# Values' product in the keys' transpose bank, key transposes ahead of the key and query block, one score mask moved forward

**Trace summary.** How to read it: one execution, slowest core, us unless ns; L and a number is a source line. 1 busy time by engine, 2 the same in 40 slices (tenths; PEclk the granted TensorE clock), 3 DMA queues, 4 the chain that set the end, 5 groups by cost and what they waited for, 6 DMA issues and landing times. The chain is left out here.

```text
span 398.5 us, 10545 instructions
## 1 busy us (share of the span) xinstructions
PE 372.2 (93%) x3489; PEld 265.7 (67%) x3489; DVE 297.6 (75%) x933; ACT 164.6 (41%) x396; POOL 277.4 (70%) x418
## 2 busy tenths in 40 slices
PE   8999899999999999999999999999889999989972
PEld 3575677777777777767777766777665756746751
DVE  2656777888878888888898787887555658799871
ACT  3172344454355344345534522524346544522310
POOL 5135857776667776677775677778869889486475
PEclk9999999999999999999999999999899999999998
DMA  7992691300210120031411003003000131019630
GB/s 235 334 272 66 176 322 37 77 19 15 45 39 19 27 65 16 16 67 37 152 35 47 16 19 78 13 17 80 15 16 27 52 120 54 0 57 312 198 137 15
DMA packets 38076, 33.32 MB, mean 84 GB/s; under 512 B 4425, under 2 KB 37224, under 8 KB 38024
## 3 DMA queue, kind: packets, MB, share of 16 engines
q1 hardware_dynamic: 35432, 28.68, 25.2%
q0 software_dynamic: 1456, 3.37, 2.9%
q10 hardware_dynamic: 1136, 0.60, 0.6%
HBM read 15.58 MB, written 13.78 MB: 74 GB/s over the span
## 5 line engine op out<-in xcount | busy, mean ns | idle before, releaser
L1519 POOL TENSOR_TENSOR s_t<-s_t,causal 128x512 f32<-128x512 f32 x64 | 80.9, 1286 | 22.9 <-ACT s_t L864 22.9
L487 PE MATMUL bank<-h1t,w_qkv 128*128 128x512 f32 x112 | 55.4, 617 | 1.9 <-DVE x L1099 1.9
L1511 POOL TENSOR_TENSOR state_wide<-state,own_pair 128x256 f32<-128x256 f32 x28 | 17.2, 613 | 35.1 <-DVE state L1089 33.0
L1135 DVE TENSOR_TENSOR s_t<-sbank,causal 128x512 f32<-128x512 f32 x64 | 40.8, 679 | 0.0
L546 PE MATMUL bank<-s_t,vp 128*32 128x128 f32 x1024 | 35.6, 280 | 3.0 <-DVE s_t L1135 1.0
L864 ACT ACTIVATE s_t<-sbank 128x512 f32<-128x512 f32 x64 | 34.2, 588 | 9.1 <-PE sbank L508 9.0
L494 PE MATMUL bank<-w_qkv,h1t 128*128 128x256 f32 x128 | 35.9, 403 | 2.2 <-DVE arena L1055 2.1
L508 PE MATMUL sbank<-arena 32*128 32x256 f32 x512 | 37.3, 406 | 0.0
L1099 DVE TENSOR_TENSOR x<-bank,x 128x256 f32<-128x256 f32 x32 | 13.6, 425 | 29.3 <-PE bank L625 29.2
L718 PE MATMUL sbank<-h1t,w 128*128 128x512 f32 x72 | 33.1, 598 | 1.9 <-DVE block_hot L1395 1.4
L625 PE MATMUL bank<-w_out,attn_t 128*128 128x256 f32 x128 | 33.3, 383 | 0.0
(11 more groups left out here) (215 smaller groups left out, 844.0 us busy)
## 6 DMA issues: line engine op xcount, KB each, us to landing
rden_t<-rden SPq DMA_DIRECT2D x64, 64.0 KB
rows<-x SPq DMA_DIRECT2D x32, 128.0 KB, 1.7
x<-in_x SPq DMA_DIRECT2D x7, 512.0 KB, 7.4
out<-x SPq DMA_DIRECT2D x7, 512.0 KB, 4.8
we<-in_we SPq DMA_DIRECT2D x1, 2048.0 KB
rows<-empty SPq DMA_DIRECT2D x1, 1419.0 KB, 6.3
rows<-empty SPq DMA_DIRECT2D x1, 1408.0 KB, 7.5
xmask<-in_mask POOLq DMA_DIRECT2D x2, 616.0 KB, 6.5
```

Source lines behind the costliest of these rows:

```text
L487: mm = pe.matmul(dst[:, :], w_qkv[:, ch, cb * P:(cb + 1) * P], h1t[:, g % 3, ch, :], start=(ch == 0), stop=(ch == CH - 1))
L1135: dve.tensor_tensor(s_t[:, r, :, :], sbank[r][:, :].rearrange("p (s q) -> p s q", s=4), causal[:, :].unsqueeze(1).to_broadcast([P, 4, P]), ...
L1519: pool.tensor_tensor(s_t[:, r, :, :], s_t[:, r, :, :], causal[:, :].unsqueeze(1).to_broadcast([P, 4, P]), ALU.mult)\
```

**Timings so far.**

| what | value |
|---|---|
| time, median of 3 runs | 399.58 us (399.4 to 399.86) |
| profiled execution, its own time | 400.33 us |
| its span | 398.5 us |
| PE busy | 372.2 us, 93% |
| PEld busy | 265.7 us, 67% |
| DVE busy | 297.6 us, 75% |
| ACT busy | 164.6 us, 41% |
| POOL busy | 277.4 us, 70% |
| PE busy from 33 to 284 us | 244.94 of 251.00 us, granted clock 1.00 |

**Reference program.**

```python
q = jax.nn.relu(q) + FEATURE_EPS
k = jax.nn.relu(k) + FEATURE_EPS
kv = jnp.cumsum(jnp.einsum('bhld,bhle->bhlde', k, v), axis=2)
k_cum = jnp.cumsum(k, axis=2)
num = jnp.einsum('bhld,bhlde->bhle', q, kv)
den = jnp.maximum(jnp.einsum('bhld,bhld->bhl', q, k_cum)[..., None], DEN_EPS)
out = num / den
...
return out @ out_w.T + out_b
```

**Patch.** The values' product goes into the second half of bank 2 (bank 0 only for tile 0). It no longer waits for the eviction of the key and query block, but for the copy of the transposed keys out of bank 2. The keys' transposes stand ahead of the block and wait for the eviction of the values before; the denominators wait for the values' eviction too. The block no longer waits for the values' eviction, and the output product waits for the block's eviction. VectorE masks the third row of scores at the start of the step, ahead of the residual addition, and the fourth where both were.

```diff
+        def v_place(t):
+            return bank[2][:, D:2 * D] if t else bank[0][:, 0:D]
...
             def values(t):
                 wait(pe, h1t_ready, t + 1)
                 for ch in range(CH):
-                    mm = pe.matmul(bank[0][:, 0:D], h1t[:, (t // GT) % 3, ch, tok(t)], w_qkv[:, ch, 2 * D:3 * D],
+                    mm = pe.matmul(v_place(t), h1t[:, (t // GT) % 3, ch, tok(t)], w_qkv[:, ch, 2 * D:3 * D],
                                    start=(ch == 0), stop=(ch == CH - 1))
...
                 wait(pe, ktok_ready, GT * g + 1)
+                wait(pe, v_ready, GT * g + 2)
                 for ch in range(CH):
                     for j in range(GT):
                         mm = pe.matmul(bank[2][32 * j:32 * j + 32, D:D + P], to_heads[:, ch, :],
...
-                if g < NG:
-                    wait(pe, x1_ready, i - 1)
-                    wait(pe, v_ready, i + 1)
-                    qk_block(g, i % GT, bank[0])
-                if i > NT:
-                    gate_products(pe, i - NT - 1, 0)
                 if is_tile(K):
                     wait(pe, qk_ready, 4 * (K // GT) + 2)
                     wait(pe, ktok_ready, K)
                     wait(pe, den_ready, -(-K // GT))
+                    wait(pe, v_ready, K + 1)
                     for ch in range(CH):
                         mm = transpose(bank[2][:, ch * P:(ch + 1) * P], kt((K // GT) % 2, ch)[:, tok(K)])
                     mm.then_inc(ktr_done, 1)
+                if g < NG:
+                    wait(pe, x1_ready, i - 1)
+                    qk_block(g, i % GT, bank[0])
+                if i > NT:
+                    gate_products(pe, i - NT - 1, 0)
...
                 if is_tile(V):
-                    wait(pe, qk_ready, min(4 * NG, 4 * g + i % GT + 1))
-                    wait(pe, x1_ready, i - 1)
+
+                    wait(pe, ktok_ready, K + 1)
                     values(V)
...
                     wait(pe, attn_ready, M + 1)
-                    if is_tile(V):
-                        wait(pe, v_ready, V + 1)
+                    wait(pe, qk_ready, min(4 * NG, 4 * g + i % GT + 1))
                     for ch in range(CH):
                         mm = pe.matmul(bank[0][:, 0:D], attn_t[:, M % 2, ch, :], w_out[:, ch, :],
...
-                dve.tensor_tensor(v_of, heads(bank[0][:, 0:D]), heads(b_v[:, :]), ALU.add).then_inc(v_ready, 1)
+                dve.tensor_tensor(v_of, heads(v_place(t)), heads(b_v[:, :]), ALU.add).then_inc(v_ready, 1)
...
+            def mask_scores(t, lo, hi):
+                for r in range(lo, hi):
+                    wait(dve, s_done, t + 1)
+                    wait(dve, num_done, t)
+                    dve.tensor_tensor(s_t[:, r, :, :], sbank[r][:, :].rearrange("p (s q) -> p s q", s=4),
+                                      causal[:, :].unsqueeze(1).to_broadcast([P, 4, P]), ALU.mult)\
+                        .then_inc(s_masked, 1)
...
+                if is_tile(M):
+                    mask_scores(M, 2, 3)
                 if is_tile(X1):
                     wait(dve, out_done, X1 + 1)
...
                 if is_tile(M):
-                    for r in range(2, RG):
...
+                    mask_scores(M, 3, RG)
```

**Estimate beforehand.** TensorE was taken to bound the attention stage. About 24 steps at 0.15 plus 0.03 us (4.3 us) and four early steps (1.6 us) gave 5.9 of 399.58 us: 393.7 us forecast, range 391.0 to 397.5.

**Effect.** Run time went down by 1.6%.

The changed kernel takes 393.69 us (392.67 to 394.46 in 4 runs), the kernel before in the same comparison 399.72 us (399.40 to 400.13). The ratio is 0.9843, 95% interval 0.9818 to 0.9867: faster by 6.0 us.

A forecast was written before the change was run, and what follows sets the result against it.

The forecast's parts named there:

- The wait: Attention steps with a key and query block: values' product waits for the block's eviction; removing it wins 0.15 us per step.
- The transposes ahead of the block: Placed where the block waited for the residual addition, they were expected to win some 0.03 us per step.
- the early part: First attention steps, without cross attention scores in the gap: TensorE stands 0.41 us; four steps at some 0.4 give 1.6 us.
- The step that failed: Forward mask on VectorE: shortens the path from the block's eviction to the numerators, which was said not to hold TensorE up.
- The way to the other side: Mask at step start delays the residual addition by 0.5 us: block 0.3 us later in 28 steps, 402.1 us; slower's chance 0.10.

**Why the prediction was right or wrong.**

The kernel became faster by 6.0 us, from 399.72 to 393.69 us, and 393.7 us had been forecast with a range of 391.0 to 397.5. The time came out as said; some of the terms did not, and that the two figures lie 0.01 us apart is luck: in the traces 6.65 us were won in the attention stage by tile 26, where the terms of the forecast add up to 5.9, and what lies outside that stretch moved the time as well.

**The main cause.** Before the change the values' product shared a bank with the key and query block and had to wait for VectorE's eviction of it, in 28 steps. TensorE was the limit, so the wait cost time; with the values in another bank it is gone, and the kernel takes 6.0 us less. That the gain hangs on this wait is shown: with that one wait put back into the changed kernel a plain step (tile 12 to tile 13, 8.26 us before) went from 8.01 to 8.37 us and the kernel took 405.98 us. But taking the wait away is not enough: the other bank by itself took 398.76 us, and won 2.56 of the 6.65 us. The rest needs the new order of the transposes and the forward mask together.

**The size of the terms.** The wait had been read as 0.15 us per step, from the idle time of the weights' loads; the starts of the products in a plain step give 0.22 us (0.57 to 0.40 us from the scores to the values, 0.96 to 0.91 us from the values to the next product). The transposes ahead of the block were expected to cover 0.03 us of the wait for the residual addition; it was 0.13 us, because the block took 1.72 instead of 1.82 us, which the busy time alone did not tell. Both gains have a part in which the first weights are loaded ahead of time: the values' loads now begin at 151.29 us, 0.07 us before their product, where loads and product both began at 156.14 before. The Trainium skill, page "TensorE: Matmul & The Clock Gate", section "Step-by-step: what each phase is for", says that TensorE pulls weight loads ahead of products in flight; these two rows agree with it.

**A cost that was left out.** The output product waits for `attn_t`, the attention's quotient, which VectorE makes; the forecast had no term for that. Now the output product starts 0.06 us after the end of `attn_t` (139.20 to 139.26) and takes 0.97 instead of 0.87 us, and so in twelve of the 25 tiles from 2 to 26. Net, a plain step gains 0.22 + 0.13 - 0.10 = 0.25 us, where 0.18 had been put down; over the 24 steps from tile 2 to tile 26 it was 4.90 us (4.3 forecast), for not every step is a plain one. In the early part it was 1.75 us (1.6 forecast, from four steps at 0.4 us), but only three steps had the wait of 0.41 us on which that term rests, and each won more: the values followed the transposes ahead of them by 0.78 or 0.79 us before and by 0.22 us after. The two errors nearly cancel.

In every fourth step, where VectorE also multiplies keys' sums and queries, much or almost all is given back: these six steps gain 0.03 to 0.16 us each. Timelines of PE and of DVE in the changed kernel, at the end of the step from tile 13 to tile 14:

```profile
154.89 0.33 PE L479 MATMUL bank<-ident,prob 128*77 128x128 f32 x1
155.38 1.13 PE L629 MATMUL bank<-w_out,attn_t 128*128 128x256 f32 x4
...
153.19 1.79 DVE L1079 TENSOR_TENSOR arena<-arena 128x512 f32<-128x512 f32 x2
154.91 0.41 DVE L1181 TENSOR_TENSOR attn_t<-bank,rden_t 128x256 f32<-128x256 f32 x1
```

The output product starts 0.49 us after the transpose ahead of it, behind `attn_t` at 155.32; before it was 0.17 us (159.73 to 159.90). That step takes 8.11 us against 8.14.

**The step that failed.** The prediction said that VectorE's path from the block's eviction to the numerators "did not hold TensorE up", and so counted the earlier mask (one of VectorE's two, moved ahead of the residual addition) as a side benefit. That was true of the kernel before and false of the changed one. With the values' bank and the new order but both masks behind the eviction, the numerators stood 0.82 instead of 0.54 us behind the product with the state, waiting for masked scores, and the kernel took 400.25 us, ratio 0.9992 (0.9963 to 1.0022). The mask is not a gain either: alone it took 403.84 us, against 400.12 us for the kernel before. Nor do the parts add up: the bank alone took 398.76 us, bank and mask 398.38 us, bank and order 400.25 us, all three 393.69 us, where the kernel before took 399.7 to 400.4. In the attention stage up to tile 26 the traces say the same: 2.56, 1.64, 1.70 and 6.65 us won. The new order brings the numerators nearer to the block's eviction, since the transposes no longer lie between them (they start 3.79 us after the block's product, 4.33 us before the change), and only the forward mask makes room for that.

**The way to the other side** was a mask that delays the residual addition. It did not happen in a plain step, where 0.25 us of VectorE's idle time were left. It did in the steps after a splitting of the biases: there the block waited up to 0.85 us (0.47 before in the same step), and three such steps took 8.89, 8.75 and 8.71 us against 8.71, 8.60 and 8.71 before. Holding the mask back there took the wait to 0.25 us but put 0.66 us before the numerators; the three steps took 8.72, 8.44 and 8.71 us, and the kernel 393.51 us in one run, which can't be told from 393.69.

**What stays open.** The profiled spans differ by 8.2 us and the medians by 6.0. By tile 26 the traces are 6.83 us apart, by the last tile 9.45: the step from tile 29 to tile 30 took 8.56 us before and 7.01 after, and in the trace before the granted clock fell there to 0.62 (286.5 to 291.0 us). With the mask alone that step took 7.01 us too, and with bank and mask 8.52, so its 1.55 us can't be put down to the change. The last stretch takes 1.25 us of that back; the granted clock was 0.94 from 335 us to the end after, and 0.98 from 345 us to the end before. An execution's time exceeds its span by 2.66 to 2.89 us in the four runs of the changed kernel and by 1.83 us in the profiled run before; why, no trace here shows.

**What to carry to other kernels.**

When two products share a bank, look at what ends the second one's wait; if it is an eviction of the first, another bank frees TensorE, but the work that ran during that wait then needs another place, and whatever was hidden behind it comes nearer. Before moving work, follow the next chain down to its slack: here masks that had room in the old order were late in the new one, and three edits gave 1.6% together where the bank alone gave 0.5% and the mask alone lost 0.9% (the new order alone was not run). In a pipelined engine measure waits by the distances between starts; idle times understated this one by a third.

**What the runs showed of the hardware.**

VectorE's products of keys' sums and queries, two of 128x512 from and to SBUF, took 1.44 us in the step before and 1.79 us in the same step after, which is the whole length of the wait that was left there and more. In the changed kernel they start at 153.19, while GpSimd adds a bias to x from 153.09 for 0.74 us; before, GpSimd's addition began 0.45 us ahead of them (157.58 and 158.03). The Trainium skill, page "SBUF — State Buffer", section "Who interferes with whom", says that a VectorE instruction with two SBUF inputs contends with a GpSimd instruction that reads SBUF. The traces of all eight kernels run here fit that; in the attention stage, the longer the two engines ran at the same time, the longer VectorE's pair of products took.

| both at work, us | VectorE's two products, us |
|---|---|
| 0 to 0.13 | 1.29 |
| 0.18 to 0.22 | 1.33 to 1.37 |
| 0.28 to 0.33 | 1.44 to 1.48 |
| 0.37 to 0.45 | 1.52 to 1.60 |
| 0.58 to 0.64 | 1.73 to 1.80 |

The scan that delays `attn_t` in a plain step behaves alike: 1.38 us with 0.30 us in common before, 1.73 us with 0.64 after. In all of these GpSimd had started first. In one step of the changed kernel the scan did; it kept 1.28 us, and GpSimd's addition took 1.67 us. Timelines of POOL and of DVE in the changed kernel, the plain step and that one:

```profile
137.07 0.73 POOL L1548 TENSOR_TENSOR x<-x,b_out 128x256 f32<-128x256 f32 x1
...
244.65 1.28 DVE L1072 TENSOR_TENSOR_SCAN arena<-arena,zero 128x512 f32<-128x512 f32 x1
...
244.78 1.67 POOL L1548 TENSOR_TENSOR x<-x,b_out 128x256 f32<-128x256 f32 x1
```

So part of what the earlier mask won on VectorE was lost again: with the values' bank and the new order but both masks behind the eviction the products had 0.32 us in common with GpSimd's addition and took 1.47 us, with the mask forward 0.64 and 1.80 us. No run moved that addition by itself, so the contention is well supported but not isolated.
